# Graph network on one core: loops unrolled, node tiles in three groups, layers 3 and 4 chained for tiles without edges

**Profile.** One profiled execution on the slowest core, in us unless ns is written; L12 is line 12 of the kernel. 1 busy time (PEld: TensorE's weight loads), 2 busy tenths in 40 slices (PEclk: granted clock), 3 DMA queues, 4 the chain that ended last, 5 costly groups with the idle time before them and its releaser, 6 DMA issues.

```text
span 2395.2 us, 45199 instructions
## 1 busy us (share of the span) xinstructions
PE 2277.9 (95%) x14017; PEld 1464.0 (61%) x14017; DVE 1607.5 (67%) x3699; ACT 940.8 (39%) x1271; POOL 933.2 (39%) x1469
## 2 busy tenths in 40 slices
PE   5999999999999999999999999999999999999954
PEld 3666666666666666666566666665666666666621
DVE  5788877775577675443699999655556666668732
ACT  2333343333344454334354445333333434333311
POOL 2333324431534442211366565455433333234354
PEclk9999999999999999999999999999999999999966
DMA  4333332225455554343688888776689988777666
GB/s 167 112 115 116 117 108 98 99 93 184 149 188 192 187 189 151 127 157 118 203 273 288 288 285 276 242 229 216 227 264 308 304 301 303 240 239 258 229 216 203
DMA packets 150732, 482.51 MB, mean 201 GB/s; under 512 B 22265, under 2 KB 22344, under 8 KB 150516
## 3 DMA queue, kind: packets, MB, share of 16 engines
q1 hardware_dynamic: 112804, 308.94, 36.7%
q0 software_dynamic: 37840, 172.47, 23.2%
HBM read 262.87 MB, written 225.76 MB: 204 GB/s over the span
## 4 chain that ended last, share of the span: by engine, by line
PE 68%; DVE 11%; issue 8%; DMA 8%; POOL 4%; ACT 1%; DVEq 0%; POOLq 0%; ACTq 0%
PE ps_h L870 56%; PE ps_z L857 7%; DMA row_in<-in_x,idx_b 4%; DVE bn L1046 2%; DVE pre L1042 2%; DMA edge_mem<-rows,idx_d 2%; DVE pre L1040 2%; PE ps_e L888 1%; DMA out<-base_out,idx_o 1%; PE ps_e L941 1%; PE ps_e L942 1%; DVE edge_mem L1104 1%; POOL rstd L566 1%; POOL edge_mem L551 1%; POOL idx_b L617 1%
## 5 line engine op out<-in xcount | busy, mean ns | idle before, releaser
L870 PE MATMUL ps_h<-w_hi,z_hi 128*128 128x384 f16 x3792 | 929.5, 327 | 0.0
L870 PE MATMUL ps_h<-w_lo,z_hi 128*128 128x384 f16 x3792 | 929.1, 327 | 0.0
L870 PE MATMUL ps_h<-w_hi,z_lo 128*128 128x384 f16 x3792 | 928.7, 327 | 0.0
L1079 DVE TENSOR_TENSOR z_lo<-ps_z,z_hi 128x768 f16<-128x768 f32 x316 | 301.8, 955 | 357.9 <-ACT z_hi L778 354.8
L870 PEld LDWEIGHTS ps_h<-w_lo,z_hi 128*128 128x128 f16 x3792 | 372.0, 98 | 247.2 <-issue 3.0
L870 PEld LDWEIGHTS ps_h<-w_hi,z_lo 128*128 128x128 f16 x3792 | 371.9, 98 | 246.9 <-issue 2.7
L870 PEld LDWEIGHTS ps_h<-w_hi,z_hi 128*128 128x128 f16 x3792 | 372.2, 98 | 219.2 <-issue 15.9
L771 ACT ACTIVATE row_out<-ps_h,grow 128x768 f32<-128x768 f32 x237 | 213.1, 899 | 544.0 <-PE ps_h L870 543.7
L857 PE MATMUL ps_z<-ident,z 128*128 128x128 f32 x1896 | 264.8, 277 | 42.4 <-ACT z L789 35.4
L778 ACT ACTIVATE z_hi<-ps_z 128x768 f16<-128x768 f32 x316 | 254.2, 804 | 46.7 <-PE ps_z L857 46.0
L857 PEld LDWEIGHTS ps_z<-ident,z 128*128 128x128 f32 x1896 | 226.5, 143 | 72.5 <-ACT z L789 40.0
(11 more groups left out here) (213 smaller groups left out, 2324.5 us busy)
## 6 DMA issues: line engine op xcount, KB each, us to landing
rows<-row_out SPq DMA_DIRECT2D x316, 384.0 KB, 3.1
row_in<-rows SPq DMA_DIRECT2D x118, 384.0 KB, 4.2
x_rows<-pre SPq DMA_DIRECT2D x79, 384.0 KB, 4.3
row_in<-x_rows SPq DMA_DIRECT2D x79, 384.0 KB, 4.0
row_in<-in_x SPq DMA_DIRECT2D x78, 384.0 KB, 3.1
rows<-e_out SPq DMA_DIRECT2D x60, 384.0 KB, 3.9
w_raw<-in_L_gnn_W SPq DMA_DIRECT2D x4, 2304.0 KB, 10.0
base_rows<-base_out SPq DMA_DIRECT2D x20, 384.5 KB, 4.3
```

The source lines that it names most:

```text
L870: last = nc.tensor.matmul(ps_h[s][:, a, 0:HALF], zp[s][:, c, :], wp[:, c, a * HALF:(a + 1) * HALF], start=(c == 0 and zp is z_hi and wp is ...
L1079: V.tensor_tensor(pair3(z_lo[t.slot]), psum_pair(ps_z), pair3(z_hi[t.slot]), ALU.subtract).then_inc(z_lo_ready, 1)
```

**Timings so far.**

| | before |
|---|---|
| time, median of three (lowest, highest) | 2389.62 us (2386.26, 2392.86) |
| span of the profiled execution | 2395.2 us |
| instructions | 45199 |
| TensorE busy | 2277.9 us, 95% |
| VectorE, ScalarE, GpSimd busy | 67%, 39%, 39% |
| chain of waits: PE, DVE, issue, DMA, POOL | 68%, 11%, 8%, 8%, 4% |
| DMA moved | 482.51 MB |
| of this on the two instruction queues | 0.75 MB and 0.34 MB |

**Reference program.**

```
def gat_conv(x, src, dst, W, att_src, att_dst, bias, n):   # self-loops are in src, dst
    h = x @ W
    e = leaky_relu((h @ att_src)[src] + (h @ att_dst)[dst], 0.2)
    e = exp(e - segment_max(e, dst)[dst])
    alpha = e / segment_sum(e, dst)[dst]
    return segment_sum(alpha[:, None] * h[src], dst) + bias

def gcn_conv(x, W, b, src, dst, n):
    h = x @ W
    dinv = rsqrt(segment_sum(ones, dst))
    return segment_sum(h[src] * (dinv[src] * dinv[dst])[:, None], dst) + b

h = maximum(layernorm(x), 0)
x = x + gat_conv(relu(gat_conv(h, W1...)), W2...)
h = maximum(layernorm(x), 0)
x = x + gcn_conv(relu(gcn_conv(h, W1'...)), W2'...)
```

**Modification.** The hardware loops go; a list of tiles in order of time replaces them. Nodes get three groups: 39 "pure" tiles whose nodes are no edge's source or destination, 20 tiles of sources that are no destination, 20 mixed tiles. A pure tile in layer 3 is followed five windows later by the same tile in layer 4, which takes its rows from the on-chip buffer `row_out` and its residual from `x1_keep`. 14 such pairs stand beside the edges of layer 2, 10 beside those of layer 3, and 15 behind all other tiles, beside the edges of layer 4. The order of the nodes is brought about by 79 scatters of 12-byte rows (`meta_rows`), a load back and three transposes. The weights are loaded, reduced and split in six parts. Index columns are used in place, without a copy on GpSimd or VectorE.

```diff
+APART = 5
+def order_of_tiles(NT, PURE, FREE, chains):
...
+    def part(name, layer, first, pairs, sources):
+        begin[name] = len(seq)
+        open_, a, b = [], 0, 0
+        while a < pairs or b < len(sources) or open_:
+            if open_ and len(seq) - open_[0].g >= APART:
+                one = open_.pop(0)
+                one.then = put(4, one.pos, chain=True)
+                one.then.of = one
+            elif a < pairs and b >= min(4, len(sources)) and (b == len(sources) or a * (len(sources) - 8) <= (b - 4) * pairs):
+                open_.append(put(3, first + a, chain=True))
+                a += 1
+            else:
+                put(layer, sources[b])
+                b += 1
...
+    part("3", 3, 0, chains[0], range(PURE, FREE))
...
+    part("4", 4, chains[0], chains[1], range(PURE, FREE))
...
+    part("5", 4, chains[0] + chains[1], PURE - chains[0] - chains[1], ())
...
     FREE = (NP - E - 1) // P
+    PURE = (NP - 2 * E - 1) // P
...
+    CHAINS = (14, 10)
+    KEEP = 6
+    EDGES = {1: begin["2"] + 2, 2: begin["3"] + 2}
+    plain_at = {begin["4"] + 2 + (8 * j) // 5: j for j in range(ET)}
+    last_at = {begin["5"] + 3 + (7 * j) // 5: j for j in range(ET)}
...
 # GpSimd
+                if w in last_at and 4 <= last_at[w] + 3 < ET:
+                    last_rows(last_at[w] + 3)
...
+                if w - 1 in last_at:
+                    last_store(last_at[w - 1])
...
+                if ORDER <= w < SCATTERED:
+                    for c in range((w - ORDER) * EACH, min(NT, (w - ORDER + 1) * EACH)):
+                        scatter(meta_rows, place_i[:, c:c + 1], meta[:, c, :], meta_stored)
...
 # ScalarE
+            def last_carry(j):
+                to = last_src[j % 4]
+                act.wait_ge(last_in[j % 4], (j // 4 + 1) * 32)
+                if j > 0:
+                    act.wait_ge(edge_done, j + (3 * ET + 2))
+                    nc.scalar.activation(to[0:1, 0:SPLIT], ps_e[0:1, 0, 0:SPLIT], ACT.Copy)
+                    nc.scalar.activation(to[0:1, SPLIT:D], ps_e[0:1, 1, 0:D - SPLIT], ACT.Copy).then_inc(carry_ready, 1)
...
 # TensorE
+                    if t.g == first_use[t.layer]:
+                        pe.wait_ge(w_ready, (t.layer - 1) * KC + c + 1)
...
+                nc.tensor.matmul(begins_ps, o[:, 3 * P:4 * P], o[:, 4 * P:4 * P + NT], start=False, stop=False,
                                  skip_group_check=True).then_inc(onehot_used, 1)
 
-            def order_mm(c, slot):
-                pe.wait_ge(place_ready, c + 1)
-                o = onehot[:, slot, :]
-                nc.tensor.matmul(perm_ps, o[:, 0:P], o[:, P:P + 3 * NT], start=False, stop=False,
-                                 skip_group_check=True).then_inc(place_used, 1)
...
+                    if w in last_at and k == 1:
+                        last_mm(last_at[w])
...
+            def last_mm(j):
+                rows = last_src[j % 4]
+                pe.wait_ge(carry_ready, 3 * ET + j + 1)
+                pe.wait_ge(edge_done, 3 * ET + j + 2)
+                nc.tensor.matmul(e_lo, same_t[:, j, :], rows[:, 0:SPLIT], start=True, stop=True, skip_group_check=True)
+                nc.tensor.matmul(ps_e[:, 1, 0:D - SPLIT], same_t[:, j, :], rows[:, SPLIT:D], start=True, stop=True,
                                  skip_group_check=True).then_inc(e_summed, 1)
...
+            def turn_meta():
+                pe.wait_ge(meta_loaded, 16)
+                rows = meta_t[0:NT, :].rearrange("t (p k) -> t k p", k=3)
+                for k in range(3):
+                    last = nc.tensor.transpose(ps_e[:, 0, k * NT:(k + 1) * NT], rows[:, k, :], ident[0:NT, 0:NT])
+                last.then_inc(mid_mm, 1)
...
-            pe.wait_ge(row_ready, 4 * NT)
-            with pe.Fori(0, ET // 4) as i:
-                for at in range(4):
-                    last_mm(i * 4 + at + 3 * ET, at % 2, last_src[at])
...
 # VectorE
+            def max_w(layer, c):
+                dve.wait_ge(w_loaded[c], 16 * layer)
+                part = V.tensor_reduce(w_top[:, layer - 1, c:c + 1], w_part(c), AX_X, ALU.max, apply_absolute_value=True)
...
+                if w == -2:
+                    for c in range(KC):
+                        max_w(1, c)
+                if w == 0:
+                    scale_w(1)
+                    for c in range(KC):
+                        low_w(1, c)
+                if w == 1:
+                    graph_columns()
```

More of the change, by code:

```diff
@@ L48 @@
 class Tile:
[L52 to L62, removed]
@@ L84, in slot_uses, with __init__ @@
[L84 to L98, removed]
+    def __init__(self, g, layer, pos, mixed=False, chain=False):
+        self.g, self.layer, self.pos, self.mixed, self.chain = g, layer, pos, mixed, chain
+        self.slot, self.slot4 = g % 2, g % 4
+        self.of = self.then = None
+        self.loaded = not (chain and layer == 4)
+        self.stored = not (chain and layer >= 3)
+        self.by_pool = layer == 2 or (mixed and layer > 2)
@@ new lines, with put @@
+APART = 5
+def order_of_tiles(NT, PURE, FREE, chains):
+    seq, begin = [], {}
+    def put(*what, **more):
+        seq.append(Tile(len(seq), *what, **more))
+        return seq[-1]
+    def part(name, layer, first, pairs, sources):
[12 more added lines that the diff above has]
+                b += 1
+    begin["1"] = 0
+    for pos in range(NT):
+        put(1, pos)
+    begin["2"] = len(seq)
+    for pos in range(FREE):
+        put(2, pos)
+    begin["2m"] = len(seq)
+    for pos in range(FREE, NT):
+        put(2, pos, mixed=True)
+    part("3", 3, 0, chains[0], range(PURE, FREE))
+    begin["3m"] = len(seq)
+    for pos in range(FREE, NT):
+        put(3, pos, mixed=True)
+    part("4", 4, chains[0], chains[1], range(PURE, FREE))
+    begin["4m"] = len(seq)
+    for pos in range(FREE, NT):
+        put(4, pos, mixed=True)
+    part("5", 4, chains[0] + chains[1], PURE - chains[0] - chains[1], ())
+    begin["end"] = len(seq)
+    return seq, begin
@@ new lines, in number_tiles, with next_of @@
+def number_tiles(seq):
+    n = dict.fromkeys(("ln", "top", "k", "li", "x", "c", "r"), 0)
+    per = {}
+    def next_of(*key):
+        per[key] = per.get(key, 0) + 1
+        return per[key]
+    for t in seq:
+        if t.layer in (1, 3):
+            t.ln = n["ln"]
+            n["ln"] += 1
+        else:
+            t.top = n["top"]
+            n["top"] += 1
+        if t.layer > 1:
+            t.k = n["k"]
+            n["k"] += 1
+        if t.loaded:
+            t.li = n["li"]
+            n["li"] += 1
+            t.in_slot = t.li % 2
+            t.in_count = next_of("in", t.by_pool, t.in_slot)
+        if t.layer == 3:
+            t.x = n["x"]
+            n["x"] += 1
+            t.x1_before = per.get(("x1", t.slot), 0)
+            if t.chain:
+                t.c = n["c"]
+                n["c"] += 1
+            else:
+                t.x1_count = next_of("x1", t.slot)
+        else:
+            t.x1_before = per.get(("x1", t.slot), 0)
+        if t.stored:
+            t.row_count = next_of("row", t.slot)
+        if t.layer == 4:
+            t.r = n["r"]
+            n["r"] += 1
+            t.res_slot = t.r % 3
+            t.res_before = per.get(("res", t.res_slot), 0)
+            next_of("res", t.res_slot)
+            t.base_before = per.get(("base", t.res_slot), 0)
+            if t.mixed:
+                t.base_count = next_of("base", t.res_slot)
+            if not t.chain:
+                t.x1_loads = next_of("x1in", t.res_slot)
+    return per
@@ L101, in wait @@
 def wait(e, sem, value):
-    if not isinstance(value, int) or value > 0:
+    if value > 0:
         e.wait_ge(sem, value)
[L107 to L137, removed]
@@ L140, in edge_tile, with build @@
[L140 to L146, removed]
+def build(nc, x, src, dst, weight, att_src, att_dst, bias, out):
     N, D = x.shape
@@ L189, in build @@
[L189 to L202, removed]
+    SCATTERED = ORDER + 20
@@ new lines, in build, with tile @@
+    ORDERED = SCATTERED + 4
+    EACH = -(-NT // 20)
+    CHAINS = (14, 10)
+    KEEP = 6
+    GATS = (1, 2)
+    T, begin = order_of_tiles(NT, PURE, FREE, CHAINS)
+    totals = number_tiles(T)
+    G = len(T)
+    def tile(w, k):
+        return T[w + k] if 0 <= w + k < G else None
+    rows_at = {(t.layer, t.pos): t for t in T}
+    EDGES = {1: begin["2"] + 2, 2: begin["3"] + 2}
+    plain_at = {begin["4"] + 2 + (8 * j) // 5: j for j in range(ET)}
+    last_at = {begin["5"] + 3 + (7 * j) // 5: j for j in range(ET)}
@@ new lines, in build, with gat_of, rows_of @@
+    assert len(plain_at) == len(last_at) == ET
+    def gat_of(w):
+        for layer, b in EDGES.items():
+            if b <= w <= b + 2 * ET:
+                j, r = divmod(w - b, 2)
+                return layer, (j if j < ET else None), (j - 1 if r == 0 and j > 0 else None), r == 0
+        return None
+    def rows_of(layer):
```

(302 more changed lines are left out.)

915 lines of the change are left out of this document (308 added, 607 removed).

**Estimate beforehand.** TensorE was taken to set the time. The terms -100 + 32 - 39 + 6 - 12 sum to -113 us; with 3 us allowed for new short waits that gave 2280 us, range 2262 to 2312.

**After the run.** The edit saved 4.5% of the run time.

The changed kernel takes 2283.45 us (median of four, 2278.45 to 2286.84) against 2389.55 us (median of four, 2386.26 to 2392.86): ratio 0.9551, 95% interval 0.9535 to 0.9567, or 106 us less.

The account below looks back on a forecast made before the run.

Parts of the forecast that it names:

- Tail minus 100 us: End of the kernel: last 20 edge tiles run beside 15 chained node tiles, leaving some 13 us behind TensorE's last product; minus 100 us.
- Last edges' matmuls in the stream, plus 32 us: Last 30 windows: matmuls of the 20 last edge tiles enter TensorE's busy stream at the body's rate; plus 32 us.
- the forecast's 1.62 us an edge tile: TensorE's rate for an edge tile's matmuls in the busy stream, from (48.6 + 48.6) / 60.
- Order matmuls, minus 39 us: Building the node order: its 84 matmuls go from TensorE; minus 39 us.
- the fear of 1.5 us lost in each of 20 windows: Windows where GpSimd scatters four columns of the order beside other work: 1.5 us lost in each, giving the range's high end.
- Third rank matmul, plus 6 us: Ranking: a third rank matmul is added on TensorE, estimated at about 6 us more.
- Weights in six parts, minus 12 us: Start of the kernel: weight loading, maximum, split and first products overlap in six parts; minus 12 us.
- Saved DRAM traffic buys nothing: Chained tiles: the DRAM traffic they save gains no time where TensorE is full.
- 3 us for new waits: Allowance of 3 us for new short waits, chiefly the edge tiles' carry that ScalarE must finish inside a window.
- a danger of 126 us: Unrolled program: fetching straight-line code could hold TensorE 0.4 us in each of 316 windows, taking the kernel to about 2406 us.

**Why the prediction was right, and which of its terms were not.**

The measured 2283.5 us lies 3.5 us from the forecast of 2280 us, and the mechanism held in the main: TensorE sets the time, so a change counts by what it takes from or adds to TensorE's stream and by the part of the run in which that stream is empty. The main cause of the 106 us is that the last 20 edge tiles now run beside 15 pairs of chained node tiles. With them put back behind the last node tile and nothing else changed the kernel took 2357.1 us, 73.7 us more. Second comes the order of the nodes without its 84 matmuls: with matmuls of the same size put back it took 2317.9 us, 34.5 us more. Third, and in no term of the forecast, come the loops: the kernel before with its loops written out took 2377.1 us instead of 2389.0. The weights in six parts and the index columns used in place were not undone by themselves.

Point by point, against the sum of the forecast. "The gap" at tile n is the start of the eviction of the n-th of the 316 node tiles in the trace after, less its start in the trace before (-12.0 us: 12.0 us earlier).

- **Tail minus 100 us.** The time behind the last product went from 113.5 to 14.3 us: minus 99.2.
- **Last edges' matmuls in the stream, plus 32 us.** The last 30 windows cost 31 us more than before (gap of -50.2 us at tile 280, -19.3 at tile 315). The size was right and its make-up not: the forecast's 1.62 us an edge tile adds up busy times that overlap. A pair takes 1.3 us, 26 us for 20, and 4.1 us more are waits, 2.8 of them once, where GpSimd issued the first eight gathers in a row before the layer-norm factors of a tile, and 1.3 for the carry (one row of sums that ScalarE hands from an edge tile to the next).
- **Order matmuls, minus 39 us.** The gap widened by 40.0 us over the windows of the order (-1.5 to -41.5), but the matmuls put back alone cost 34.5 us: here too the 39 us were overlapping busy times, and the other 5 to 6 us, which go with VectorE's one-hot work, were in no term. 79 scatters of 12-byte rows on GpSimd, 78.4 us of its time, held TensorE up nowhere; the fear of 1.5 us lost in each of 20 windows did not come true.
- **Third rank matmul, plus 6 us.** The gap shrank by 2.4 us over the 11 rank columns between tiles 4 and 26, 0.22 us each, so 4.4 us for 20.
- **Weights in six parts, minus 12 us: mis-sized.** At tile 4 the gain is 12.0 us, but it holds 5 us that were only put off. The maximum over the second layer's weights ends in an all-reduce on GpSimd; in the kernel before it stalled TensorE near 65 us, in the changed one it does so near 220 us, and 6.5 us of the gain are given back between tiles 26 and 28. 5.5 us stayed. This is the step that failed: the sum looked at the first products and not at where the work moved from their neighbourhood lands.
- **Saved DRAM traffic buys nothing.** Right for the stores: with 78 stores of 384 KB put back the kernel took 2279.2 us, the same within its spread.
- **3 us for new waits: too small.** The edges of layer 3 now get their rows too late: TensorE waits 7.9 us in six places for the carry of an edge tile, and the gap shrinks by 7.6 us between tiles 224 and 280. GpSimd issues a gather one edge tile ahead, and the distance is one or two windows. The size differs from run to run: in the traces of the kernels with the stores, the matmuls or the tail put back, which change nothing else in these windows, the stretch costs 6.3, 12.8 and 15.1 us more than before, with 6.5, 10.9 and 11.6 us of such waits.
- **Missing: the loops.** The forecast named straight-line code only as a danger of 126 us. In the kernel before, writing the loops out gained 11.9 us by the times (the two traces lie 20 us apart, but that of before is a long run). The Trainium skill, "Runtime: NRT & Kernel Launch", section "Instruction fetch mechanics", says that straight-line code is prefetched behind execution, while a taken branch out of the fetched pages stalls. The first half agrees with the runs: with 2.50 MB of instructions instead of 1.09 the kernel became faster. The second fits the 0.5 us a loop turn, but no run here separates fetch from the loop's registers.

The missed terms cancel: +6.5 at the start and some +5 or more at the edges of layer 3 against -12 of the loops. Hence the good number, which is in part luck; the sum was not as exact as it looks. The three experiments give 73.7 + 34.5 + 11.9 = 120 us, and the start keeps 5.5 us. Against them stand 4.4 us of rank matmuls and 6.3 to 15.1 us of late rows: 106 to 115 us, beside the 106 us measured.

The two new waits, in the trace after. First GpSimd near 213 us (start, us, instruction, idle before it and its releaser): the all-reduce itself is short, but GpSimd does nothing else for 6.1 us before and 7.1 us behind it.

```profile
206.58 0.27 POOL L615 TENSOR_SCALAR nmr<-mv,rstd 128x1 f32<-128x1 f32 x1
212.99 0.38 POOL L703 PARTITION_ALL_REDUCE w_scale<-w_scale  x1 [6.14 <-issue]
220.42 0.18 POOL L611 TENSOR_SCALAR veps<-mv 128x1 f32<-128x1 f32 x1 [7.06 <-issue]
```

Each pause begins with `MODIFY_POOL_CONFIG` records on GpSimd's queue, which belong to the instruction that comes next (count, duration in ns, first and last start in us):

```profile
L703 POOLq MODIFY_POOL_CONFIG  x2: 11/11/11, 207.0 to 207.1; - x2
L611 POOLq MODIFY_POOL_CONFIG  x2: 82/82/83, 213.3 to 213.4; - x2
```

The layer-norm factors of the next tile come late, and the chain of waits shows what it costs: TensorE waited 3.4 us, and then its transposes took 1.54 us instead of 0.65 and its products 7.87 us instead of 5.85, at a granted clock of 0.50 at first.

```profile
221.74 1.03 ACT z L795
...
222.82 1.54 PE ps_z L876 x6
224.36 7.87 PE ps_h L893 x36
232.23 0.65 PE ps_z L876 x6
```

In the busy times by stretch (stretch, length, PE, PEld, DVE, ACT, POOL, clock, DMA, GB/s), that place and one where a wait of 2.8 us, up to 2059.5 us, left the clock as it was:

```profile
223.00:225.00 2.00, 2.00 (x9) 1.55 (x9) 0.00 (x0) 1.15 (x2) 0.00 (x0) 0.50 0.49 72
2059.50:2062.00 2.50, 2.50 (x17) 1.78 (x18) 0.74 (x1) 2.32 (x3) 0.00 (x0) 1.00 0.11 39
```

Then one of the late gathers beside the edges of layer 3, in the chain of waits: issued at 1750 us, when GpSimd was done with a scatter of output rows (1747.79 to 1749.63 us), landed 6.4 us later, and the carry and the edge matmul stand behind it.

```profile
1749.93 1.01 POOL edge_mem L599
1750.95 0.30 issue
1751.25 6.41 DMA edge_mem<-rows,pos_dst
...
1758.07 0.47 ACT edge_mem L833
1758.54 0.04 issue
1758.58 0.92 PE ps_e L960 x2
```

**What to carry to other kernels.**

Where one engine is full, price a change by that engine's time alone, and look for stretches where it is empty: a serial chain of 5 us a step costs only its TensorE time (1.3 us a step here, and a few short waits) once it stands beside 9 us of independent work, even if the chain itself gets a little longer. Do not add up busy times of matmuls that overlap; take the distance between starts. When slow work is moved away from the start, follow it to its new place before booking the gain. Put a price on loop turns too: once a window is full to the last half microsecond, a turn shows (0.5 us here).

**What the runs showed of the hardware.**

- A short stall of TensorE can cost twice its length, and its length alone does not tell. The 3.4 us of waiting near 220 us put tile 28 6.5 us back: the transposes and the products behind it ran slower (1.54 and 7.87 us instead of 0.65 and 5.85), at a granted clock of 0.50 and then 0.75 on the mean. A wait of 2.05 us near 1645 us in the kernel before also left a clock of 0.53, but one of 2.8 us near 2058 us in the changed kernel left it at 1.00. In the tail with the last edges alone, matmuls with gaps between them, the granted clock was 0.53, near the lower of the two levels, 1.2 GHz; in the full stretches it was 1.00. The Trainium skill, "TensorE: Matmul & The Clock Gate", Part 1, says that the low clock is the resting state and that activity lifts it; the traces agree.
- An all-reduce of one column over the partitions on GpSimd shows as 0.38 us busy, but where `MODIFY_POOL_CONFIG` records stand before it and before the next layer-norm instruction, GpSimd was out for 13.6 us (206.9 to 220.4 us). At 592 us, with such records before it alone and gathers on both sides, it was idle for 7.2 us before and 0.2 us behind. At 1068 us, between gathers and without such records, it was not idle before it (under 0.1 us). So the pause goes with these records and not with the all-reduce; no run moved or removed one.
- Issuing a scatter of 128 rows of 12 bytes took GpSimd 992 ns on the mean, one of 128 rows of 3,072 bytes 1343 ns: 256 times the bytes for 1.35 times the time.
